# Second layer norm and routing of most batches inside the last attention batches

### What is the reference?

```python
h = layernorm(x)                                   # over the 128 channels, eps 1e-5
q, k, v = split(h @ W_qkv + b_qkv)                 # 16 heads of 8
s = where((i - j < 0) | (i - j >= 32), -inf, q @ k.T / sqrt(8))
x = x + softmax(s) @ v @ W_out + b_out
h = layernorm(x)
probs = softmax(h @ w_router)                      # 8 scores
e = argmax(probs); g = 2 * max(probs)
routed = g * (silu(h @ w_gate[e]) * (h @ w_up[e])) @ w_down[e] if e < 7 else 0   # hidden 512
shared = ((h @ ws_up) * silu(h @ ws_gate)) @ ws_down                            # hidden 512
out = x + routed + shared
```

### What was edited?

The second norm of batches 0 to 4 is computed in parts on GpSimd during the attention of batches 5 to 7, with the reciprocal deviation as a power of -0.5; batches 5 to 6 and batch 7 follow in two further groups. GpSimd, ScalarE and VectorE share the writing of the normalised rows. TensorE turns batches 0 to 4 and routes 0 to 3 between the attention steps of batches 6 and 7, and runs the first quarter of the shared expert's first products ahead of attention's last step. GpSimd's weight splitting from tile 20 on comes after the residuals. VectorE's choice of experts and the placing of the tokens are ordered anew among the shared expert's steps. Matmuls that only keep the clock up are added at the start (`WARM`, `FILL`), the pads are written one piece at a time from an earlier point, and the low parts of the turned rows move later for all but the first batches.

```diff
-    WARM = 96
+    WARM = 128
+    FILL = 10
...
             sp.wait_ge(VD_zero, 1)
             downs, pads = iter(range(NE)), iter(range(MT // PADS))
+            def load_or_pad():
+                e = next(downs, None)
+                if e is not None:
+                    load_down(e)
+                    return
+                piece = next(pads, None)
+                if piece is not None:
+                    sp.wait_ge(pad_ready, 1)
+                    write_pads(piece)
             for n in range(B):
                 for half in range(2):
                     spread_values(n, half)
-                    e = next(downs, None)
-                    if e is not None:
-                        load_down(e)
-                    else:
-                        sp.wait_ge(pad_ready, 1)
-                        for piece in itertools.islice(pads, 3):
-                            write_pads(piece)
+                    load_or_pad()
+                    load_or_pad()
...
                     last = pool.tensor_scalar(
-                        xn[:, k, :], x_all[:, g, :], mean[:, g : g + 1], rstd[:, g : g + 1], ALU.subtract, ALU.mult
+                        xn[:, k, :], x_all[:, g, :], rstd[:, g : g + 1], ln_b[:, g : g + 1], ALU.mult, ALU.add
                     )
...
+            ln2_steps = [0]
...
+            def then(*several):
+                for ins in several:
+                    ln2_steps[0] += 1
+                    ins.then_inc(ln2_step, 1)
+                pool.wait_ge(ln2_step, ln2_steps[0])
+            def moments(lo, hi):
+                pool.wait_ge(st2_done, hi)
+                t = slice(lo, hi)
+                me, mo = stats[:, t, 1], stats[:, t, 4]
+                then(
+                    pool.tensor_tensor(ln_a[:, t], me, mo, ALU.subtract),
+                    pool.tensor_tensor(mean[:, t], me, mo, ALU.add),
+                    pool.tensor_tensor(ln_ve[:, t], stats[:, t, 2], stats[:, t, 5], ALU.add),
+                )
+                then(
+                    pool.tensor_tensor(ln_a[:, t], ln_a[:, t], ln_a[:, t], ALU.mult),
+                    pool.tensor_scalar(mean[:, t], mean[:, t], -0.5, 0.0, ALU.mult, ALU.add),
+                    pool.tensor_scalar(ln_ve[:, t], ln_ve[:, t], 1.0 / D, EPS, ALU.mult, ALU.add),
+                )
+                then(pool.tensor_scalar(ln_a[:, t], ln_a[:, t], 0.25, 0.0, ALU.mult, ALU.add))
+                then(pool.tensor_tensor(ln_ve[:, t], ln_ve[:, t], ln_a[:, t], ALU.add))
+            def deviations(lo, hi):
+                t = slice(lo, hi)
+                then(pool.tensor_tensor(rstd[:, t], ln_ve[:, t], power[:, 0:1].to_broadcast([P, hi - lo]), ALU.pow))
+            def shifts(lo, hi):
+                t = slice(lo, hi)
+                pool.tensor_tensor(ln_b[:, t], mean[:, t], rstd[:, t], ALU.mult).then_inc(norm2_ready, 1)
+            def normalise_rows(b, group):
+                pool.wait_ge(norm2_ready, group)
+                for g in range(b * TPB, (b + 1) * TPB):
+                    last = pool.tensor_scalar(
+                        rows[:, g, 0, 0:D], x_all[:, g, :], rstd[:, g : g + 1], ln_b[:, g : g + 1],
+                        ALU.mult, ALU.add,
+                    )
+                last.then_inc(rows_by_pool, 1)
+            def first_parts():
+                pool.wait_ge(xn2T_ready, 1)
+                pool.wait_ge(pv_done, (B - 1) * TPB + 1)
+                pool.tensor_copy(xn2T_hi[:, 0:T], xn2T[:, 0:T]).then_inc(first_hi_ready, 1)
+                pool.wait_ge(logits_done, TPB)
+                pool.wait_ge(first_hi_ready, 1)
+                pool.tensor_tensor(xn2T_lo[:, 0:T], xn2T[:, 0:T], xn2T_hi[:, 0:T].bitcast(f32), ALU.subtract).then_inc(
+                    first_lo_ready, 1
+                )
+            G1, G2 = 5 * TPB, (B - 1) * TPB
+            EARLY = 5 * TPB
+            for g in range(EARLY):
                 b, k = divmod(g, TPB)
                 residual(g)
                 split(g // 2, g % 2 == 1)
@@ -451,19 +521,33 @@
                     normalise(b + 3)
                 if k == 3 and b + 2 < B:
                     add_bias(b + 2)
-            split((NT - 1) // 2, True)
-            def normalise_rows(b):
-                pool.wait_ge(rstd_ready, 3)
-                for g in range(b * TPB, (b + 1) * TPB):
-                    last = pool.tensor_scalar(
-                        rows[:, g, 0, 0:D], x_all[:, g, :], mean[:, g : g + 1], rstd[:, g : g + 1],
-                        ALU.subtract, ALU.mult,
-                    )
-                last.then_inc(rows_first, 1)
-            normalise_rows(0)
-            normalise_rows(1)
+            residual(EARLY)
+            moments(0, G1)
+            residual(EARLY + 1)
+            deviations(0, G1 // 2)
+            residual(EARLY + 2)
+            deviations(G1 // 2, G1)
+            shifts(0, G1)
+            residual(EARLY + 3)
+            add_bias(B - 1)
+            for b in range(3):
+                residual(EARLY + 4 + b)
+                normalise_rows(b, 1)
+            residual(G2 - 1)
+            first_parts()
+            moments(G1, G2)
+            residual(G2)
+            deviations(G1, G2)
+            shifts(G1, G2)
+            residual(G2 + 1)
+            normalise_rows(5, 2)
+            residual(G2 + 2)
+            moments(G2, NT)
+            deviations(G2, NT)
+            shifts(G2, NT)
+            for n in range(EARLY, NT):
+                split(n // 2, n % 2 == 1)
...
                 elif first is not True:
                     evict_proj(b - 1, TPB - 1)
+            def normalise_rows(b, group):
+                act.wait_ge(norm2_ready, group)
+                for g in range(b * TPB, (b + 1) * TPB):
+                    last = nc.scalar.activation(
+                        rows[:, g, 0, 0:D], x_all[:, g, :], ACT.Identity, bias=ln_b[:, g : g + 1], scale=rstd[:, g : g + 1]
+                    )
+                last.then_inc(rows_by_act, 1)
+            def turned_batch(b):
+                act.wait_ge(rows_turned, b + 1)
+                act.wait_ge(s_done, (B - 1) * TPB if b < 4 else NT)
+                nc.scalar.copy(xn2T[:, b * T : (b + 1) * T], psA[:, :]).then_inc(xn2T_ready, 1)
+            def high_part(b):
+                act.wait_ge(xn2T_ready, b + 1)
+                act.wait_ge(pv_done, NT)
+                nc.scalar.copy(xn2T_hi[:, b * T : (b + 1) * T], xn2T[:, b * T : (b + 1) * T]).then_inc(xn2T_hi_ready, 1)
             def batch(b, odd, edge=None):
                 step(b, 0, odd, first=edge)
                 if edge is True:
+                    evict_xnT(1)
                     evict_q(1, 1, first=True)
                     evict_k(1, 1)
                 elif edge != "last":
                     evict_k(b + 1, 1 - odd, heads=(2, 3))
+                else:
+                    turned_batch(2)
                 step(b, 1, odd, first=edge)
                 if edge != "last":
                     evict_v(b + 1, 1 - odd, first=edge is True)
+                else:
+                    turned_batch(3)
                 if edge not in ("last", "next"):
                     evict_xnT(b + 2)
                 step(b, 2, odd, first=edge)
-                if edge not in ("last", "next"):
+                if edge == "next":
+                    turned_batch(0)
+                    normalise_rows(3, 1)
+                elif edge == "last":
+                    turned_batch(4)
+                    return
+                else:
                     evict_q(b + 2, odd)
                 step(b, 3, odd, first=edge)
-                if edge not in ("last", "next"):
+                if edge == "next":
+                    turned_batch(1)
+                    normalise_rows(4, 1)
+                else:
...
                 if c >= 2 or not first:
                     act.wait_ge(h_done, b * NC + (c - 1))
+                else:
+                    act.wait_ge(pv_done, NT - 1)
                 nc.scalar.activation(sg[:, c % 2, :], psS[:, c % 2, 512:], ACT.Silu).then_inc(silu_done, 1)
-            turned_batch(0)
-            deviations(NT - TPB, NT, 4)
-            turned_batch(1)
             shared_silu(0, 0, first=True)
-            for c in range(1, NC):
-                shared_silu(0, c, first=True)
-                turned_batch(2 * c)
-                turned_batch(2 * c + 1)
-            for c in range(NC):
-                shared_silu(1, c)
-            shared_silu(2, 0)
+            evict_proj(B - 1, TPB - 2)
+            normalise_rows(6, 2)
+            shared_silu(0, 1, first=True)
+            turned_batch(5)
+            high_part(1)
+            shared_silu(0, 2)
+            turned_batch(6)
+            shared_silu(0, 3)
+            turned_batch(7)
+            high_part(2)
+            shared_silu(1, 0)
             act.wait_ge(logit_d_ready, 1)
             nc.scalar.activation(logit_e[:, :, :], logit_d[:, :, :], ACT.Exp).then_inc(logit_e_ready, 1)
-            for c in range(1, NC):
```

(268 more changed lines are left out.)

9 lines of the change are left out of this document (2 added, 7 removed).

### Where does the old version spend its time?

How to read it: one execution, slowest core, us unless ns; L and a number is a source line. 1 busy time by engine, 2 the same in 40 slices (tenths; PEclk the granted TensorE clock), 3 DMA queues, 4 the chain that set the end, 5 groups by cost and what they waited for, 6 DMA issues and landing times. The chain is left out here.

```text
span 386.3 us, 13009 instructions
## 1 busy us (share of the span) xinstructions
PE 333.5 (86%) x4952; PEld 263.9 (68%) x4952; DVE 234.4 (61%) x578; ACT 174.1 (45%) x304; POOL 168.4 (44%) x219
## 2 busy tenths in 40 slices
PE   7567989969998879439999999958999999999990
PEld 7245565645656455337988888846898998989970
DVE  5935988857898878817866533333454555545540
ACT  1627657635665642334534222212445455454530
POOL 6553567445755343460000677773334333343331
PEclk9889999969999989757999999989999999999997
DMA  8952222223454421000000122330322222223200
GB/s 204 358 184 80 54 76 75 61 70 113 120 169 143 135 75 41 3 0 0 3 2 0 35 87 102 112 111 31 87 72 65 78 60 72 71 65 79 63 14 0
DMA packets 40421, 30.62 MB, mean 79 GB/s; under 512 B 5792, under 2 KB 36772, under 8 KB 40370
## 3 DMA queue, kind: packets, MB, share of 16 engines
q1 hardware_dynamic: 36800, 23.17, 21.7%
q0 software_dynamic: 2880, 6.43, 4.6%
q10 hardware_dynamic: 690, 0.26, 0.4%
HBM read 13.72 MB, written 11.95 MB: 66 GB/s over the span
## 5 line engine op out<-in xcount | busy, mean ns | idle before, releaser
L501 POOL DMA_INDIRECT out<-y,tok_u x38 | 37.3, 981 | 72.2 <-DVE y L1057 72.2
L1072 DVE SCALAR_TENSOR_TENSOR Pr<-psS,xs,PT 128x256 f32<-128x256 f32 x76 | 33.3, 479 | 45.9 <-PE psS L1364 37.0
L754 DVE TENSOR_REDUCE row_max<-psS 128x16 fp32r<-128x1024 f32 x32 | 39.1, 1224 | 19.1 <-PE psS L1137 18.6
L790 DVE STREAM_TRANSPOSE PT<-Pr 128x1024 f32<-128x1024 f32 x32 | 39.5, 1235 | 5.9 <-ACT Pr L573 5.9
L411 POOL TENSOR_TENSOR rows<-rows,proj 128x128 f32<-128x128 f32 x31 | 14.1, 455 | 66.5 <-ACT proj L579 66.5
L892 DVE TENSOR_TENSOR hT<-psS,PT 128x512 f32<-128x512 f32 x32 | 22.1, 692 | 34.4 <-PE psO L1300 23.2
L1380 PEld LDWEIGHTS psB<-down_sb,Pr 128*128 128x128 f32 x304 | 39.7, 191 | 4.2 <-issue 1.0
L642 ACT ACTIVATE PT<-psS 128x512 f32<-128x512 f32 x32 | 19.1, 598 | 50.4 <-PE psS L1292 37.3
L1380 PE MATMUL psB<-down_sb,Pr 128*128 x304 | 40.1, 275 | 0.8 <-ACT Pr L673 0.8
L1166 PEld LDWEIGHTS psO<-VD,PT 128*32 128x32 f32 x2048 | 22.7, 112 | 22.9 <-issue 17.8
L476 POOL DMA_INDIRECT sorted_rows<-rows,half_pos_u x16 | 15.6, 974 | 52.2 <-DVE pos_u L976 43.9
(11 more groups left out here) (174 smaller groups left out, 757.2 us busy)
## 6 DMA issues: line engine op xcount, KB each, us to landing
sorted_rows<-pad_row SPq DMA_DIRECT2D x19, 264.0 KB
VD<-V SPq DMA_DIRECT2D x120, 36.0 KB, 2.4
xs<-sorted_rows SPq DMA_DIRECT2D x38, 66.0 KB, 2.1
base<-sorted_rows SPq DMA_DIRECT2D x38, 64.0 KB, 1.8
rows<-in_L_attn_x SPq DMA_DIRECT2D x8, 256.0 KB, 5.7
gate_sb<-in_L_ffn_w_gate SPq DMA_DIRECT2D x1, 1792.0 KB, 10.1
up_sb<-in_L_ffn_w_up SPq DMA_DIRECT2D x1, 1792.0 KB, 14.5
down_sb<-in_L_ffn_w_down SPq DMA_DIRECT2D x7, 256.0 KB
```

Source lines behind the costliest of these rows:

```text
L501: pool.indirect_dma_start(out=out_list, out_offset=bass.IndirectOffsetOnAxis(tok_u[:, r : r + 1], 0), in_=y[:, r, :], in_offset=None, boun ...
L754: nc.vector.tensor_reduce(row_max[:, k % 2, :], s, AX.X, ALU.max).then_inc(max_done, 1)
L790: nc.vector.transpose(PT[:, k % 2, :], Pr[:, k % 2, :]).then_inc(pt_done, 1)
L1072: nc.vector.scalar_tensor_tensor(out=hs[:, r % 2, h], in0=psS[:, r % 2, h], scalar=xs[:, q, GATE : GATE + 1], in1=sg[:, r % 2, h], op0=ALU ...
```

### How long did it take before?

| | TensorE | VectorE | ScalarE | GpSimd |
|---|---|---|---|---|
| busy us in the span | 333.5 | 234.4 | 174.1 | 168.4 |
| share of the span | 86% | 61% | 45% | 44% |

### What was predicted before the run?

The prediction took the kernel to be bound by a chain, not an engine, at the change. Gains of 26 us less attention delay, stalls and a remaining wait gave about 19 us net: 367.5 us, between 361 and 376.

### What happened to the run time?

Change in run time: -8.0%.

The changed kernel took 359.17 us (median of 4 runs, 354.36 to 362.15) against 386.37 us (median of 4, 384.87 to 387.02). The ratio is 0.920, with a 95% interval of 0.915 to 0.925; it leaves out two executions of the changed kernel that were disturbed, that is, over 1.5% above its fastest (362.15, which is the profiled one, and 361.76), so it is lower than the ratio of the medians. The forecast was 367.5 us with a range of 361 to 376. The profiled execution's span is 360.4 us, 25.9 less than before.

What follows compares the result with a forecast made beforehand.

Steps and rivals of the forecast that it cites:

- the chain and its length: Between tile 29's projection and the first shared product: of 18.1 us about 2.5 remain as the last attention step, 15.5 go.
- the forecast's terms: Gains of 15.5, about 5, 2 and 3.5 us, sum 26; given back 3 to 4, 2 to 3 and 1; net about 19.
- rows that come late: GpSimd's rows arrive barely a step before their turning, and the last batch's norm crosses GpSimd: 2 to 3 us of stalls.
- the wait for the first sorted rows: Before the first expert: of 4.16 us idle, 3.5 go as the choice ends sooner; its tighter chain may keep 1 us.
- three to four us of delay in attention: Five turned and four routed batches, 7 us of TensorE, enter the late attention stage and delay it by 3 to 4 us.
- the start under 1 us: Extra warm matmuls and smoother pad writes are worth under 1 us either way.
- the experts are untouched: The expert stage stays as it is.
- the forecast's way to a slower kernel: Slow GpSimd power makes residuals late, stalling in-order TensorE and ScalarE in late attention: over 20 us lost, 390 us; slower 0.05.

### Why the forecast had the side right and the gain too small

**The main cause.** In the kernel before TensorE stood, at the end of attention, in a chain of waits for the second norm and its inputs; the changed kernel computes that norm and turns the rows while attention still runs. The gain of 25.9 us in the traces is 20.2 us between tile 24's turned probabilities and the first expert output row, and 5.45 us up to tile 24, which the new start carries. The chain in the kernel before was 3.55 us for tile 31's turned probabilities, behind VectorE's moments of 28 tiles, then 1.15 for the last heads, 4.02 and 1.99 for normalised rows, 0.95 for a low part, much of it at half clock:

```profile
159.74 1.19 PE L1166 MATMUL psO<-VD,PT 128*32 128x36 f32 x64 [3.55 <-DVE PT L790]
...
162.81 0.80 PE L1175 MATMUL psO<-wout_sb,OT 128*128 128x128 f32 x2 [1.15 <-DVE OT L811]
167.62 1.11 PE L1261 MATMUL psA<-ident,rows 128*128 128x128 f32 x4 [4.02 <-POOL rows L459]
170.72 1.11 PE L1261 MATMUL psB<-ident,rows 128*128 128x128 f32 x4 [1.99 <-POOL rows L459]
```

Now the first shared product starts 1.04 us after tile 29's projection instead of 18.10.

Runs split the 20.2 us up. With turning, routing and the first shared product put back behind attention, tile 24 to the first output row took 4.2 to 4.6 us more (median 364.38 us against 359.22, its two lower executions 2.2 above the changed kernel's mean): that is the overlap. With the choice of experts spread as before, the stretch from the first shared product to the first output row took 3.8 to 4.8 us more (median 364.70, the two lower executions 2.4 above): that is the early choice. The rest, some 11 to 12 us, is put down to the norm's chain. With only the overlap put back, the first shared product still came 11.5 us nearer to tile 24 than in the kernel before. The early norm was not run alone: the new sharing of the rows and the weight splitting put off come with it, and a share of theirs in the 11.5 us is not ruled out.

**Right: the chain and its length.** The forecast took 15.5 us off the path between tile 29's projection and the first shared product, with one attention step still to be done. The gap shrank by 17.06, and that step stands behind the first shared product. It named two batches turned and routed in the gap; the trace has two turned and one routed. From tile 29's projection to the first output row, the forecast's terms make 22.5 us net (its 19 and the 3.5 of delay that it put into attention before), and 19.45 came.

**Too small by 3 us: the shared stage's own stalls.** The forecast gave 2 to 3 us for rows that come late, and 1 us that would be left of the wait for the first sorted rows. The trace shows 1.78 us for the last batch's rows and nothing left of the final wait, but 3.17, 1.09 and 0.64 us of TensorE waiting on VectorE, which does the whole choice between two shared steps: 6.7 us in all against 3.5. The first wait may in part be a collision. VectorE's four normalising operations for the last batch took 2.60 us while GpSimd split weights. Four operations of that size in the kernel before took 1.11 us, when GpSimd was idle; they were another batch's, and written with mean and deviation.

```profile
160.70 2.60 DVE L982 TENSOR_SCALAR rows<-rows,rstd,ln_b 128x128 f32<-128x128 f32 x4 [1.43 <-POOL ln_b L493]
```

```profile
175.06 1.11 DVE L871 TENSOR_SCALAR rows<-rows,mean,rstd 128x128 f32<-128x128 f32 x4
```

The Trainium skill, "SBUF — State Buffer", section "Who interferes with whom", says that VectorE in a two-port mode and GpSimd exclude each other for a whole instruction; the 2.60 against 1.11 us agrees with it, but no run took the splitting away.

**Wrong: three to four us of delay in attention.** The step was that five turned and four routed batches would hold attention's last tiles up by 3 to 4 us. From tile 24's turned probabilities to tile 29's projection the changed kernel needs 26.57 us, the old one 27.28 (25.19 in a second trace of the changed kernel, 26.21 in the old kernel with the new start), so there is no delay to be seen, and the 0.7 us less is no more than what two traces of one code differ by. The added work has its price: without it, tiles 24 to 31 take 23.62 us instead of 25.22 to 26.60. But the old kernel lost more in the same tiles, which I had not read: 2.07 us of TensorE waiting for the transfer of the values, and half clock after it. Windows of the kernel before and then of the changed one:

```profile
140.00:151.00 11.00, 9.19 (x284) 5.55 (x284) 8.09 (x14) 2.84 (x5) 3.10 (x5) 0.84 0.21 55
```

```profile
140.00:151.00 11.00, 11.00 (x322) 8.57 (x321) 8.31 (x16) 6.75 (x13) 8.18 (x20) 1.00 0.13 30
```

The mean clock rose from 0.84 to 1.00 of full speed, from a mix of 1.2 and 2.4 GHz to 2.4 throughout. The Trainium skill, "TensorE: Matmul & The Clock Gate", section "What's actually happening", has these two levels and that activity releases the upper one; the two windows agree. The added turning is not needed for the full clock here: with the turning put back behind attention, the clock was 1.00 over tiles 24 to 31 as well, though TensorE was busy for only 20.71 of 23.62 us. What is gone is the wait of 2.07 us, which the old kernel with the new start still shows (1.74 us, with the clock at 0.84 over the 11 us behind it). Why the values no longer come that late stays open. The pads are one suspect: the old kernel still issues pad writes at 129.73 and 138.38 us, the changed one its last at 124.21. No run changed them alone.

**Wrong: the start under 1 us.** The forecast called the extra warm matmuls and pads worth under 1 us and passed over the new order beside them. The old start held the first tile's shifted scores behind batch 1's turning, which waits for GpSimd's normalised rows (2.65 us in the kernel before). It also held the exponentials behind batch 1's eviction and a table load of 1.28 us on ScalarE, which the new order puts where ScalarE is idle. And TensorE's clock was 0.72 from 12 to 24 us, against 1.00 now. With the start of before in the changed kernel, tile 0's turned probabilities come 4.13 us later (1.7 from the lower clock, 2.4 from the order, by its rows) and the kernel took 366.38 us, 7.2 more; with the new start alone in the old kernel they come 6.26 us sooner and the kernel took 383.85 against 388.71 us, 4.9 less. This is the largest miss: 5.45 us up to tile 24 in the traces against none. Only the 5.87 us at tile 0 are the start's own; the tiles between differ by some us from execution to execution, so that they differed by just 0.42 here is luck.

**Right: the experts are untouched**, 114.3 and 114.0 us from the first output row to the end. The power on GpSimd, the forecast's way to a slower kernel, took 2.00 us for 10 columns and 1.65 for 8. It held no residual up: the first power ended at 122.54 us, and the projection that the next residual adds was ready only at 123.61.

```profile
120.54 2.00 POOL L489 TENSOR_TENSOR rstd<-ln_ve,power 128x10 f32<-128x10 f32 x1
123.74 0.46 POOL L424 TENSOR_TENSOR rows<-rows,proj 128x128 f32<-128x128 f32 x1 [1.20 <-issue]
```

In sum: 19 us forecast, plus 5.45 for the start, plus 4.2 for the attention tiles, less 3.05 for the shared stage, plus 0.3 at the end, is 25.9.

### What carries over to other kernels?

Where engines keep program order, look for the stage boundary at which every engine waits for the same short chain, and pull what that chain computes into the stage ahead, piece by piece as its inputs are ready; here that, with the choice of experts put earlier, made 20.2 of 25.9 us. Price each hunk of a diff by the waits around it, also one that looks like housekeeping: a swap of calls with some warm matmuls at the start was worth 4.1 to 6.3 us at the first tile, part of it because ScalarE's table load came out of the path. And before charging a stage for added work, read what the stage loses already: the work laid into a stretch with a transfer wait and a half clock left that stretch no longer than it had been.

### What did the runs show of the hardware that was not expected?

GpSimd's two-step scalar operation on 128x128 float32 took 793 ns with a subtraction first, 445 ns as add and multiply, and 455 ns as multiply and add. A GpSimd power with 128 partitions took 1.03 us for 4 columns, 1.65 for 8 and 2.00 for 10.

Executions differ in attention: tiles 0 to 24 took 91.69, 92.51, 96.79 and 98.99 us in four traces that run the same code there. The two longer ones are the changed kernel's, and the two shorter ones those with the turning, or the choice of experts, put back as before, edits that touch only later stages. Some traces hold one gap of TensorE in which it waits for nothing that the profile shows, with a lower clock behind it (3.17 us in the kernel before, 3.76 in the changed one's first trace, none in its second):

```profile
77.39 0.63 PE L1228 MATMUL psS<-mask_h,pick_h 64*32 64x512 bf16 x8 [3.76 <-issue]
```

Between 40 and 116 us the longest of the four has this gap and the next one 4.3 us of waits for the values' transfer, the two short ones 1.3 and 0.8 us of such waits. What sets either off was not found.
